# Attention heads in pairs of 64-row blocks, and two parts of queries and keys made on GpSimd

**Profile.** How to read it: one execution, slowest core, us unless ns; L and a number is a source line. 1 busy time by engine, 2 the same in 40 slices (tenths; PEclk the granted TensorE clock), 3 DMA queues, 4 the chain that set the end, 5 groups by cost and what they waited for, 6 DMA issues and landing times.

```text
span 968.4 us, 15733 instructions
## 1 busy us (share of the span) xinstructions
PE 927.7 (96%) x5130; PEld 417.1 (43%) x5130; DVE 704.5 (73%) x1933; ACT 550.0 (57%) x1033; POOL 146.9 (15%) x388
## 2 busy tenths in 40 slices
PE   8979999999999999999999998999999999999998
PEld 8833533434334344444444544334333434324443
DVE  5688888879888757644454666899699998885742
ACT  5014554654656657684437362377576776686573
POOL 1022002002010012210111120022001112022210
PEclk7878999999999999999999998999999999999999
DMA  8040322013120113000020234012422141004301
GB/s 314 33 114 25 79 68 74 21 43 103 37 83 18 50 33 105 3 8 1 1 67 6 67 91 112 7 47 89 104 73 63 38 116 25 2 19 121 80 3 33
DMA packets 66324, 57.50 MB, mean 59 GB/s; under 512 B 19407, under 2 KB 63427, under 8 KB 65988
## 3 DMA queue, kind: packets, MB, share of 16 engines
q1 hardware_dynamic: 64996, 54.73, 19.9%
q10 hardware_dynamic: 1248, 1.77, 0.5%
HBM read 31.01 MB, written 24.49 MB: 57 GB/s over the span
## 4 chain that ended last, share of the span: by engine, by line
PE 83%; DVE 9%; issue 3%; ACT 2%; DMA 1%; POOL 0%; SPq 0%; ACTq 0%; DVEq 0%; POOLq 0%
PE pv_bank L1552 16%; PE bank L1530 11%; PE bank L1507 11%; PE bank L1532 6%; PE bank L1534 4%; PE bank L1663 3%; PE bank L1658 3%; PE bank L1611 3%; PE bank L1510 3%; PE bank L1612 3%; PE bank L1645 2%; PE bank L1577 2%; PE bank L1518 2%; DVE mx L1286 2%; PE bank L1480 2%
## 5 line engine op out<-in xcount | busy, mean ns | idle before, releaser
L1031 ACT ACTIVATE pr<-bank 128x512 f32<-128x512 f32 (+1 forms) x704 | 371.1, 601 | 150.0 <-PE bank L1532 98.4
L1283 DVE CUSTOM_DVE_ANT_0 bank<-bank,mask_q 128x512 f32<-128x512 f32 x256 | 170.7, 714 | 30.9 <-PE bank L1507 29.3
L1286 DVE TENSOR_REDUCE mx<-bank 128x1 f32<-128x512 f32 x256 | 161.3, 681 | 29.6 <-PE bank L1507 28.8
L1530 PE MATMUL bank<-qs,ks 103*128 103x512 bf16 x512 | 177.5, 385 | 3.5 <-DMA qs<-mrow 2.8
L1507 PE MATMUL bank<-ks,qs 97*128 97x512 bf16 x512 | 165.8, 394 | 8.2 <-issue 7.8
L1552 PE MATMUL pv_bank<-pr,va 128*32 128x512 f32 x1024 | 136.7, 607 | 0.2
L1532 PE MATMUL bank<-mask_k,identb 128*128 128x512 bf16 x256 | 98.4, 384 | 0.0
L1288 DVE TENSOR_REDUCE mx<-bank 128x4 f32<-128x308 f32 x192 | 81.2, 469 | 19.5 <-PE bank L1510 18.9
L1530 PEld LDWEIGHTS bank<-qs,ks 103*128 103x128 bf16 x512 | 46.3, 98 | 113.5 <-ACT pr L1031 37.4
L1507 PEld LDWEIGHTS bank<-ks,qs 97*128 97x128 bf16 x512 | 47.1, 99 | 98.7 <-issue 27.5
L927 POOL CAST mp<-mx 128x16 bf16<-128x16 f32 x80 | 16.4, 205 | 476.6 <-DVE mx L1283 176.1
(11 more groups left out here) (223 smaller groups left out, 1228.1 us busy)
## 6 DMA issues: line engine op xcount, KB each, us to landing
qs<-q_parts SPq DMA_DIRECT2D x40, 384.0 KB, 4.7
q_parts<-xn SPq DMA_DIRECT2D x20, 384.0 KB, 2.6
ks<-k_parts SPq DMA_DIRECT2D x64, 96.0 KB, 2.3
q_parts<-xn SPq DMA_DIRECT2D x20, 256.0 KB, 2.2
k_parts<-u SPq DMA_DIRECT2D x8, 384.0 KB, 2.4
q_parts<-u SPq DMA_DIRECT2D x20, 128.0 KB, 2.1
qs<-mrow SPq DMA_DIRECT2D x160, 6.0 KB
late<-late_w SPq DMA_DIRECT2D x1, 2432.0 KB, 14.5
```

What stands on the lines that cost most here:

```text
L1031: act.activation(pr[0:K, 4 * (group % NSLOT) + t % 4, :], bank(k)[0:K, :], ACT.Exp, scale=SCALE).then_inc(act_done, 1)
L1283: dve.tensor_tensor_reduce(b[:, :], b[:, :], mask_q[:, qb, :], 1.0, -3e38, ALU.add, ALU.max, dst[:, qb, g, e:e + 1]).then_inc(dve_done, 1)
L1286: dve.tensor_reduce(dst[:, qb, g, e:e + 1], b[:, :], AX.X, ALU.max).then_inc(dve_done, 1)
L1530: ins = pe.matmul(b[:, :], ks[s][0:ROWS, e, g, kb * P:(kb + 1) * P], qs[s][0:ROWS, g, :], start=True, stop=(a != 0))
```

**Timings so far.**

- measured time: 969.01 us
- span of the profiled execution: 968.4 us
- TensorE matmul busy: 927.7 us (96%)
- VectorE busy: 704.5 us (73%)
- ScalarE busy: 550.0 us (57%)
- GpSimd busy: 146.9 us (15%)
- DMA share of the 16 engines' span, main queue: 19.9%
- chain that ended last: TensorE 83%, VectorE 9%, issue 3%, ScalarE 2%, DMA 1%
- 200 to 350 us: TensorE, VectorE, ScalarE busy: 149.7, 118.9, 85.3 us, granted clock 1.00

**Task.**

```python
def _attn(q, k, v, mask):            # H = 16, HD = 8
    s = jnp.einsum('bqhd,bkhd->bhqk', q, k) / np.sqrt(HD)
    s = jnp.where(mask, s, jnp.finfo(s.dtype).min)
    a = jax.nn.softmax(s, axis=-1)
    return jnp.einsum('bhqk,bkhd->bqhd', a, v)
```

**Modification.** The stack of a head pair becomes two blocks, one at partitions 0 to 63 and one at 64 to 127 (1 mask row, 48 rows of parts, 3 rows of maxima each). Keys lose their second copy for the other head. `max` and `exp` become steps over a pair of heads and two neighbouring banks: one matmul in each row half, or in attention 0's `exp` four 64 x 64 quadrants and then four more for the mask, for which a copy of the mask with its halves swapped is made by DMA once. ScalarE's exponential takes two banks in one instruction, as do VectorE's unmasked maxima. The maxima of four query blocks are transposed in one matmul in place of four. VectorE makes only the first remainder of a query or key; GpSimd makes the second and third part. Constant rows come by DMA in place of ScalarE and GpSimd fills. The ring of exponentials has three slots of four heads in place of two, and the planner's weights are others.

```diff
-STACK = 2 * HD * COMBOS
-MASKROW = STACK
-MROW = STACK + 1
-ROWS = MROW + 6
+HALF = P // 2
+SROW = 1
+STACK = HD * COMBOS
+MROW = SROW + STACK
+ROWS = MROW + 3
...
-NSLOT = 2
+NSLOT = 3
...
-        ks = shared("ks", [P, 2, G, T], BF16)
+        ks = shared("ks", [P, G, T], BF16)
...
+            def pair(step):
+                return bank_all[:, BANK[step]:BANK[step] + 2, :]
...
+                def mask_swap(k, s):
+                    sp.wait_ge(dve_done, count("dve", (1, "mask_t", TB - 1)))
+                    for e in range(2):
+                        sp.dma_start(mask_s[HALF * e:HALF * (e + 1), :, :], mask_k[HALF * (1 - e):HALF * (2 - e), :, :]).then_inc(swapped, 16)
...
+                def parts(k, s, a, w):
+                    pool.wait_ge(dve_done, count("dve", k))
+                    part, rest = [qpart(w, s, c) for c in range(3)], r1[w][s][:, :]
+                    link(pool, pool_link, n, pool.tensor_copy(part[1], rest))
+                    pool.tensor_tensor(part[2], rest, part[1], ALU.subtract).then_inc(pool_done, 1)
...
-                    act.activation(pr[0:K, 4 * (group % NSLOT) + t % 4, :], bank(k)[0:K, :], ACT.Exp, scale=SCALE).then_inc(act_done, 1)
+                    at = 4 * (group % NSLOT) + 2 * (p % 2)
+                    act.activation(pr[0:K, at:at + 2, :], pair(k)[0:K, :, :], ACT.Exp, scale=SCALE).then_inc(act_done, 1)
...
-                    do(dve.tensor_copy(part[1], rest))
-                    dve.tensor_tensor(part[2], rest, part[1], ALU.subtract).then_inc(dve_done, 1)
...
+                    if a == 0:
+                        for e in range(2):
+                            ins = dve.tensor_tensor_reduce(b[:, e, :], b[:, e, :], mask_q[:, qb, :], 1.0, -3e38, ALU.add, ALU.max, dst[:, e, g, qb:qb + 1])
+                        ins.then_inc(dve_done, 1)
+                    elif a in SELF:
+                        dve.tensor_reduce(dst[:, :, g, qb], b[:, :, :], AX.X, ALU.max).then_inc(dve_done, 1)
...
                     if a in SELF:
-                        g, e, qb = 2 * hg + t // 8, t // 4 % 2, t % 4
-                        ins = pe.matmul(b[:, :], qs[s][0:R, g, qb * P:(qb + 1) * P], ks[s][0:R, e, g, :], start=True, stop=True)
+                        g, qb = 2 * hg + p // TB, p % TB
+                        for e in range(2):
+                            r = HALF * e
+                            ins = pe.matmul(b[:, e, :], qs[s][r:r + MROW, g, qb * P:(qb + 1) * P], ks[s][r:r + MROW, g, :], start=True, stop=True)
...
-                    for t in range(TB):
-                        ins = pe.transpose(b[32 * (hg % 2):32 * (hg % 2) + 12, t * P:(t + 1) * P], mp[s][:, hg % 2, t].rearrange("p g c e -> p (g c e)"), identb[:, :])
-                    ins.then_inc(pe_done, 1)
...
+                    pe.transpose(b[0:MAXCOLS, 0:P], mp[s][:, hg % 2, :], identb[:, :]).then_inc(pe_done, 1)
...
+                    if a == 0:
+
+                        for e in range(2):
+                            r = HALF * e
+                            for c in range(2):
+                                pe.matmul(b[HALF * c:HALF * (c + 1), e, :], ks[s][r:r + ROWS, g, kb * P + HALF * c:kb * P + HALF * (c + 1)], qs[s][r:r + ROWS, g, :], start=True, stop=False)
+                        for e in range(2):
+                            r = HALF * e
+                            for c in range(2):
+                                m = mask_k if c == e else mask_s
+                                ins = pe.matmul(b[HALF * c:HALF * (c + 1), e, :], identb[r:r + HALF, r:r + HALF], m[r:r + HALF, kb, :], start=False, stop=True)
                     else:
-                        ins = pe.matmul(b[0:NK, :], ksc[s][0:ROWS, g, e, :], qs[s][0:ROWS, g, :], start=True, stop=True)
+                        for e in range(2):
+                            r = HALF * e
+                            if a in SELF:
+                                ins = pe.matmul(b[:, e, :], ks[s][r:r + ROWS, g, kb * P:(kb + 1) * P], qs[s][r:r + ROWS, g, :], start=True, stop=True)
+                            else:
+                                ins = pe.matmul(b[0:NK, e, :], ksc[s][r:r + ROWS, g, :], qs[s][r:r + ROWS, g, :], start=True, stop=True)
```

More of the change, by code:

```diff
@@ L101, with pairs @@
 }
-def tiles(a):
-    return 16 if a in SELF else 4
+def pairs(a):
+    return 8 if a in SELF else 2
 def of(s, *steps):
@@ L192, in tables @@
 def tables():
-    return of(1, ("mods", 0), ("mods", 1), ("mask_q",), ("keys_init", 0), ("keys_init", 1), ("keys_init", 2), *[("mask_t", kb) for kb in range(TB)], ("bias_rows",), ("anchors_",),
+    return of(1, ("mods", 0), ("mods", 1), ("mask_q",), *[("mask_t", kb) for kb in range(TB)], ("mask_swap",), ("bias_rows",), ("anchors_",),
               ("e2_t", 0), ("e2_t", 1), ("e2_out", 0), ("e2_out", 1), ("e2_out", 2)) + [("give", "gates")]
@@ L225 @@
 TABLE = {"exp": 1, "l1_exp": 1, "router_exp": 1, "gate": 1, "expert_h": 2, "gate_h": 2, "mlp_h": 3}
-BANKS, MAX_BANKS, EXP_BANKS, PV_BANKS = 7, 3, 3, 1
+BANKS, MAX_PAIRS, EXP_PAIRS, PV_BANKS = 7, 2, 2, 1
+NEVER = 1e9
+ROW_MODES = {"pv": 1, "max": 2, "exp": 2, "weigh": 4}
+SWITCH = .1
 WARM, WARM_FIRST = .22, 24
-TABLE_LOAD, TABLE_KEPT = 1.3, -155.5521
+TABLE_LOAD, TABLE_KEPT = 1.3, -5.46541
 RUN_OF = {("mlp_h", 0): True, ("mlp_h", FC - 1): False, ("gate_h", None): True, ("expert_h", 2 * E - 1): False}
-EAGER = {"chain": 0.402302, "rows": 0.079655, "max": 0.045613, "exp": 0.067963, "pv": -0.094917, "tables": 0.167988}
-URGE = ((1.48002, 0.56757, -0.01121, -0.28919, 0.53438, 0.18988, -0.51151, -1.49688),
[3 rows of a table removed]
+EAGER = {"chain": 0.40984, "rows": 0.06714, "max": 0.04463, "exp": 0.05896, "pv": -0.10697, "tables": -0.19338}
+URGE = ((1.46529, 0.74343, 0.07091, -0.18, 0.22051, 0.13454, -0.19966, -0.72798),
[3 rows of a table added]
+OWN = {"rows": (0.01293, -0.02153, 0.72796, -0.06036, 0.04158),
+       "max": (0.06623, -0.14477, 0.64026, 0.0023, 0.27266),
+       "exp": (0.11445, 0.10996, 0.16247, 0.00804, 0.52722),
+       "pv": (-0.42342, -0.01241, 0.13311, -0.24504, 0.18239)}
+SAME = 0.00436
 CLOSING, CORE_PHASE = ("attn_out", "mlp_add", "l1_add"), {0: 0, 1: 1, 2: 4, 3: 5, 4: 6}
-FAIR, CAP = 0.0018983, 75.05742
+FAIR, CAP = 0.0017697, 52.10127
 class Order:
@@ L251, in __init__, with mode_of, turn @@
         self.pv_banks, self.pv_bank, self.pv_after = [None] * PV_BANKS, {}, {}
-        self.fill = {}
+        self.fill, self.mode = {}, 0
+    def mode_of(self, item):
+        return 3 if item[1:3] == ("exp", 0) else ROW_MODES.get(item[1], 0)
+    def turn(self, item):
+        return SWITCH if STEPS[item[1]][0] == "pe" and self.mode_of(item) != self.mode else 0.
     def holds(self, item):
@@ L266, in before @@
         if kind == "max":
-            a, hg, t = rest
+            a, hg, p = rest
             first = [me("sp", "stack", a, 0, hg // 2)] + ([me("sp", "stack", a, 1, hg)] if a in SELF else [me("sp", "ctx_stack", CL[a])] + ([me("pool", "bias", 2)] if a == 2 else []))
             second = []
-            if len(self.maxima) >= MAX_BANKS:
-                first.append(("dve", self.maxima[-MAX_BANKS]))
-            if t == 0 and len(self.rows[lane]) >= 2:
+            if len(self.maxima) >= MAX_PAIRS:
+                first.append(("dve", self.maxima[-MAX_PAIRS]))
+            if p == 0 and len(self.rows[lane]) >= 2:
                 second.append(("pool", self.rows[lane][-2]))
@@ L275, in before @@
         if kind == "exp":
[L276 to L280, removed]
+            a, hg, p = rest
+            first, second = [me("sp", "max_rows", a, hg), ("dve", (1, "e2_out", 2)), ("sp", (1, "mask_swap"))], []
+            if len(self.exps) >= EXP_PAIRS:
+                first.append(("act", self.exps[-EXP_PAIRS]))
+            if hg % 2 == 0 and p == 0:
                 free = [self.known([dep] if dep else []) for dep in self.pv_banks]
@@ L286, in before @@
                 second.append(me("act", "v", a))
-            if t % 4 == 0 and len(self.groups) >= NSLOT:
+            if p % 2 == 0 and len(self.groups) >= NSLOT:
                 second.append(("pe", self.groups[-NSLOT]))
@@ L308, in before @@
         if kind == "ctx_stats":
[L309 removed]
+            return [me("sp", "load")], []
         if kind == "mods":
@@ L330, in before @@
         if kind == "ctx_stack":
-            return [me("sp", "ctx_out")] + ([me("pe", "exp", {1: 1, 2: 2}[rest[0]], HG - 1, 3)] if rest[0] else []), []
+            return [me("sp", "ctx_out")] + ([me("pe", "exp", {1: 1, 2: 2}[rest[0]], HG - 1, 1)] if rest[0] else []), []
         if kind == "v":
@@ L395, in start, with bank_times @@
         if freed_by(item):
-            free = [self.known([dep] if dep else []) for dep in self.banks]
-            free = [when for when in free if when is not None]
-            if not free:
+            free = self.bank_times(item)
+            if min(free) >= NEVER:
                 return None
             at = max(at, min(free))
-        return max(at, self.free[STEPS[item[1]][0]]), later
```

(111 more changed lines are left out.)

161 lines of the change are left out of this document (76 added, 85 removed), and 6 rows, old and new, of the table URGE.

**Effect.** The edit saved 5.2% of the run time.

The changed kernel takes 918.26 us (four runs, 913.73 to 922.78) against 970.02 us on the same chip: a ratio of 0.9483, with an interval of 0.9437 to 0.9528. It is faster, by 52 us where 124 us were forecast.

What follows compares the result with a forecast made beforehand. The prediction took TensorE to bound the kernel: 969 us, less 162 us for overlapping score matmuls, plus 38 us for shape changes, bank waits and the GpSimd detour, gives 845 us, range 795 to 900 us.

Steps and rivals of the forecast that it cites:

- TensorE as the bound before: Whole kernel before the change: TensorE bounds it, busy for 96% of the span and holding 83% of the chain.
- Half of the 324 us of score matmuls (1472 at 0.22 us) goes, 162 us: Score and mask matmuls on TensorE: if row blocks overlap, a head pair takes the time of one, saving 162 us.
- I take 38 us for all that: Allowance of 38 us lost to block-shape changes on TensorE, VectorE bank waits and the longer way to the queries' DMA.
- maxima steps on TensorE: Transposing maxima on TensorE: one transposition in place of four was said to add little; no size given.
- the masked stage: Masked reductions stay at 714 ns each; VectorE, 79% busy from 200 to 350 us, will more often end bank waits.
- VectorE's total of 640 us: VectorE's estimated remaining work over the kernel, some 640 us, is below 845 us and so was called no floor.
- Changes of block shape: TensorE now switches shape between maxima, exp, P·V and full-array work; a cost inside the 38 us, without its own size.
- GpSimd: hidden, as expected: Two operations handed to GpSimd take about 33 us off VectorE; the longer way to the queries' DMA is mostly hidden.
- The way to the other side: Row halves run one after the other: masked exp costs 113 us more, nothing gained, about 1080 us; slower's chance 0.04.

**Why the prediction was right in the mechanism and wrong in the size.**

The main cause of the shorter time is that two matmuls in the two row halves take the time of one, which, with smaller terms, takes about 143 us off TensorE's order, as estimated from the starts of all matmuls in the two traces. The main cause of the missing part is that about 95 us of this come back, 78 us as waits and 17 us as half clock.

**TensorE as the bound before: right.** Cutting 185 us of work off VectorE in the kernel before (its self-attention maxima over a quarter of the keys) took the time from 966.38 to 956.42 us only. TensorE was busy for 96% of the span and held 83% of the chain.

**Half of the 324 us of score matmuls (1472 at 0.22 us) goes, 162 us: right.** Some 155 us went. Two matmuls in the two row halves start together, and a pair follows a pair after 0.23 us; four quadrants follow four after 0.24 us, where single matmuls came every 0.22 us. The Trainium skill, in TensorEngine Tiling (Array Packing), section "Theoretical Speedup", says up to 2x where a dimension is at most 64; the traces agree, with 0.23 us for two in place of 0.44 us. That this overlap is the main cause of the gain is shown by taking it away: with both heads of a pair put through the same row half, in the same order of steps, TensorE's order needed some 168 us more, and at full clock one of these matmuls followed another after 0.215 us. That kernel took 1172.02 us (1135.03 to 1186.54), of which a large part is the lower clock.

**"I take 38 us for all that": this step failed.** It was to cover changes of block shape, longer waits for banks and the way over GpSimd. The traces show 39 us for the changes of shape alone (412 more of them at about 0.095 us), 78 us more of waits (48 to 78 us, by how the steps are grouped), and 17 to 25 us more of half clock, which it did not have at all. Some 25 us came off the maxima steps on TensorE, which it had put at little. So -155 - 25 + 39 + 78 + 17 = -46 us, near the 48 us between the two profiled spans (968.4 and 920.6 us): 114 of the forecast 162 us did not come through, where 38 us were set.

**The reasoning behind it: totals of engines do not bound an interleaved order.** The prediction named the masked stage, where VectorE would hold the banks more often, but then called VectorE's total of 640 us no floor, because it is below 845 us, and did not weigh ScalarE's exponentials at all. TensorE fills a pair of banks in 0.23 us (0.48 us masked), while VectorE needs 1.22 us and ScalarE 1.02 us to empty one; there are seven banks, so three pairs, and TensorE executes in its planned order. Once its own work no longer filled the time, a late bank became a wait. TensorE's waits for maxima and exponentials together grew from 2.7 to 35.8 us. It is not one engine's rate: VectorE's self-attention maxima cut to a quarter gave 900.86 us, ScalarE's exponentials cut to a quarter 903.54 us, both cuts together 864.89 us, about twice the sum of the single gains, and with both the waits for maxima and exponentials fell to 6.8 us. The work of the two engines on the banks together therefore holds back 4 to 5% of the time before, the lower figure with the better clock of that run taken off. The cuts also shorten the way from the maxima to the exponentials, so how much of this is the banks alone is not shown. The Trainium skill's same page, section "PSUM Bottleneck", warns that after a 4x speed-up of TensorE the copy out of PSUM may become the bottleneck, and advises to use both ScalarE and VectorE for it. Here, after at most 2x, the waits of 35.8 us agree, and both engines share the emptying already.

**Changes of block shape: named, not priced.** The distance of 0.32 us in place of 0.22 to 0.24 us could be read before: the last score matmul ahead of a column-blocked P·V group already stood that far from it (0.31 us). The planner of the changed kernel itself counts 0.1 us for each change (`SWITCH = .1`). The Trainium skill's section "Key Properties" on the same page says that a change of tiling mode drains TensorE; the 0.32 us agree.

**The clock was left out.** The mean granted clock fell from 0.970 to 0.942, that is from 6% to 12% of the span at the lower of the two levels (1.2 GHz in place of 2.4). Four executions of the changed kernel took 922.78, 920.74, 915.78 and 913.73 us at 0.942, 0.947, 0.949 and 0.953: the order of the times is that of the clock, and 9 us go with 0.011 of it, so 17 to 25 us for a fall of 0.028 are of that size.

**GpSimd: hidden, as expected, and a gain that was not counted.** The prediction took 33 us off VectorE and counted no gain for it. With the two operations back on VectorE and the same order of steps the kernel took 928.07 us: some 10 of the 52 us come from this half of the change, although GpSimd takes 0.61 and 1.16 us for what VectorE does in 0.45 and 0.74 us. The handing over to GpSimd stayed in that run, so its cost alone is not shown.

**The way to the other side** was that the halves would run one after the other, at about 1080 us. They overlap. Forced through one row half, the kernel took 1172.02 us. About 163 us of its profiled 1181.8 us are added half clock, at a mean of 0.806, and without them it would be near 1019 us, less than the 1080 us. The prediction's sum also counted the column halves of the masked exponentials one after the other.

What stays open: how the remaining waits (DMA of the maxima, chain from P·V to projection, order of steps) divide, and how much another order could take back; no run changed the order. The third slot of the ring of exponentials, the planner's new weights and the constant rows by DMA were never run apart, so their share of the 52 us is not known.

**What to carry to other kernels.**

When a matmul is made twice as fast, price the stage by the pair of times "fill a bank, empty a bank" for every engine that empties banks, not by the totals of the engines; here some 143 us less for TensorE became 48 us. To see who holds TensorE up when several engines could, shorten each alone and then both: here single gains of 1.5 and 1.2% stood against 5.3% together, a shared limit that neither single run shows. Count the changes of block shape in the planned order and give each its price from a trace.

**What the runs showed of the hardware that was not expected.**

With the two heads' matmuls forced through one row half, TensorE was busy for 96% of the span, as much as in the kernel before, but the granted clock was 0.806 (0.803 to 0.844 in four executions) against 0.970, and 0.66 from 50 to 200 us, where 144.49 of 150 us were busy. A busy TensorE was thus no sign of a full clock here. What in its work the clock responds to, the fewer rows in use at a time or the order, these runs do not separate.
